# Slot attention with its way to the first score reordered: slot weights first, twelve tiles' statistics in the first steps, x in longer pieces, the second group turned later

## The chip, the cores and the metric

The kernel runs on 8 cores of one Trainium2 chip, two dies of four cores. Every core computes the shared slot attention for all 1024 tokens until its last iteration and writes its own 128 tokens at the end. The metric is the device time of the slowest core in microseconds, as a median over runs.

## The reference, cut to what matters

```python
def _L0_xattn_ref(slots, P, Wq, Wk, Wv, gru_wih, gru_whh, gru_bih, gru_bhh, slot_norm_w, input_norm_w):
    Pn = rmsnorm(P, input_norm_w)
    k_proj = Pn @ Wk.T
    v_proj = Pn @ Wv.T
    for _ in range(3):
        sn = rmsnorm(slots, slot_norm_w)
        q_proj = sn @ Wq.T
        scores = jnp.einsum('bkd,bmd->bkm', q_proj, k_proj) * SCALE
        attn = jax.nn.softmax(scores, axis=-2)
        attn = attn / (jnp.sum(attn, axis=-1, keepdims=True) + EPS)
        updates = jnp.einsum('bkm,bmd->bkd', attn, v_proj)
        slots = gru_cell(updates, slots, gru_wih, gru_whh, gru_bih, gru_bhh)
    return slots
x = x + jnp.tanh(g_xattn[0]) * _L0_xattn_ref(_layernorm(x), ctx_1024, ...)
...
```

Three further stages follow, a feed-forward part, a cross-attention and a second feed-forward part; the change doesn't touch them. x has 1024 rows of 128, ctx_1024 has 6404 rows of 128. The softmax of the slot attention runs over the slots, which are the 1024 rows of x, so their order among themselves does not matter.

## The kernel before, in words

The context's 6404 rows are 51 tiles of 128 rows (UT), in 13 groups of four (G, GT). Three iterations of slot attention run over the 51 tiles; in each step j of an iteration TensorE makes the scores of tile j + 3 (L789 to L791: high times high, high times low, low times high, in two halves of 512 slots), VectorE takes their maximum (L1109, in `shift`), ScalarE the exponentials (L974, `exps`) and the high half of the scaled rows (L980), VectorE the low half (L1133, called low values below), GpSimd the low half of the exponentials (L1080), and TensorE the values (L812, L819, L826).

What comes ahead of the first step, and the work of the first iteration that lies beside the steps, is in the class `Opening`. It has one function for each engine (`load` for the DMA queue of SyncE, `gpsimd`, `vector`, `tensor`, `scalar`), written out in the order in which that engine runs it, and one for the work beside step j (`gpsimd_step`, `vector_gap`, `tensor_step`, `scalar_gap`, `scalar_step`), which is set by tables: TURNS (step in which a group is turned), STATS (tiles whose statistics VectorE takes in a step), SQUARES, ROOTS, SCALES and LN_SCALES (steps of the scales of a chunk), CHUNKS (the tiles of one context load) and POOL_ROWS (the tiles whose rows GpSimd scales; ScalarE has the others). Engines wait for each other through semaphores, and each runs its own list in order.

The opening in data: x is loaded (L350), its statistics give two scales; the rows scaled with one of them (`xr`, L596 on ScalarE and L375 on GpSimd) are turned by TensorE (L536), copied out (L601 and L445) and multiplied with the product of the slot weights into the first query (L546, L548). That product needs slot_w turned (L539, L540), copied (L599), multiplied (L542) and copied with a scale (L604). The query is split into a high half (L611, ScalarE) and a low half (L451, VectorE). The context's tiles get statistics (L458, L461), squares (L467 to L469), roots (L621 to L623) and a scale (L479), their rows are scaled (L627, L381), turned (L560) and split (L632 high, L508 low, `low`). The x rows with the other scale (`xn`, L385 on GpSimd; slot rows below) become the slots later, in the steps of SLOTS. The product for the input gates (wvi, L551, copied at L616) is wanted at the end of the iteration. `keep_awake` (L61) lets TensorE multiply zeros; the opening begins with 24 of these fillers.

```python
CHUNKS = [(0, 8), (8, 20), (20, 36), (36, UT)]
    TURNS = {0: 2, 5: 3, **{9 + 4 * n: 4 + n for n in range(G - 4)}}
```

## Time and profile before

| | us |
|---|---|
| median of 3 runs (832.19 to 832.25) | 832.24 |
| the profiled execution | 832.17 |
| its span, core 3, the slowest | 830.5 |
| busy in the span: TensorE, VectorE, GpSimd, ScalarE | 803.9, 558.3, 490.0, 475.4 |

The profiled execution's own time is that of all eight cores from start to end; a span is from the first to the last instruction of one core, and every row of a trace counts from its start. TensorE is busy for 97% of the span. The 40 slices of the profile are 20.8 us each; the first one has TensorE at six tenths, the second at eight, and nearly all others at nine or more. The DMA engines are at eight tenths in the first two slices.

### The profile page before, as it was taken

How to read it: one execution, taken by the hardware profiler on the slowest of the kernel's cores; microseconds unless marked ns; L12 is line 12 of the kernel's file. 1: busy time of each engine (PE TensorE's matmuls, PEld its weight loads, DVE VectorE, ACT ScalarE, POOL GpSimd, SP SyncE). 2: the span in 40 equal slices, each digit the busy share in tenths (PEclk: the TensorE clock that was granted, in tenths of full speed). 3: DMA queues.
4: the chain of work that ended last, by engine and by line, in shares of the span. 5: the costliest groups of instructions: out<-in, count | busy, mean ns of one | idle time of the engine just before them, and what ended most of it. 6: DMA issues, size and time to landing. Idle time of an engine off the chain costs nothing. (4 is left out here: it accounts for less than half of the span.)

```text
span 830.5 us, 16776 instructions; the slowest of 8 cores (825.9 to 830.5 us)
## 1 busy us (share of the span) xinstructions
PE 803.9 (97%) x6157; PEld 489.2 (59%) x6157; DVE 558.3 (67%) x1215; ACT 475.4 (57%) x975; POOL 490.0 (59%) x603
## 2 busy tenths in 40 slices
PE   6899999999999999999999999999999999999998
PEld 3577677755777777445555766555444444444458
DVE  4889887767888888599984487783764466421133
ACT  3577777666666666689986645335334433444441
POOL 2788888835988888257860056445445555555630
PEclk8999999999999999999999999999999999999999
DMA  8800000000000000000005600000000000000000
GB/s 209 219 3 2 2 2 1 2 1 1 2 2 2 2 2 2 2 0 2 1 2 178 229 1 2 1 1 1 2 0 1 1 1 0 1 1 1 0 1 4
DMA packets 11410, 18.38 MB, mean 22 GB/s; under 512 B 960, under 2 KB 10688, under 8 KB 10816
## 3 DMA queue, kind: packets, MB, share of 16 engines
q1 hardware_dynamic: 11328, 17.32, 7.0%
q8 instruction: 48, 0.79, 0.4%
q14 instruction: 34, 0.28, 0.1%
HBM read 17.25 MB, written 0.07 MB: 21 GB/s over the span
## 5 line engine op out<-in xcount | busy, mean ns | idle before, releaser
L1776 POOL TENSOR_TENSOR x_exps_lo<-x_exps 128x512 f16<-128x512 f32 (+2 forms) x204 | 171.0, 841 | 180.5 <-ACT x_exps L1760 140.8
L1760 ACT ACTIVATE x_exps<-ps 128x512 f32<-128x512 f32 (+2 forms) x255 | 130.2, 512 | 181.3 <-PE ps L1690 180.9
L1080 POOL TENSOR_TENSOR slot_exps_lo<-slot_exps 128x1024 f16<-128x1024 f32 (+1 forms) x102 | 189.0, 1854 | 43.9 <-ACT slot_exps L974 43.2
L1109 DVE TENSOR_REDUCE slot_mx<-ps 128x1 f32<-128x1024 f32 x153 | 186.3, 1218 | 16.0 <-PE ps L791 13.2
L974 ACT ACTIVATE slot_exps<-ps,slot_nb 128x1024 f32<-128x1024 f32 x153 | 168.9, 1104 | 12.5 <-DVE slot_nb L1112 11.2
L1798 DVE TENSOR_REDUCE run_max<-ps 128x1 f32<-128x512 f32 (+1 forms) x208 | 130.2, 664 | 51.3 <-PE ps L1663 48.7
L789 PE MATMUL ps<-slot_qh,ctx_rms_t_hi 128*128 128x512 f16 x302 | 114.7, 380 | 5.1 <-ACT slot_exps L974 3.4
L980 ACT ACTIVATE slot_vh<-ctx_rows,slot_rec 128x129 f16<-128x129 f32 x153 | 61.7, 404 | 92.7 <-DVE slot_rec L1120 92.7
L790 PE MATMUL ps<-slot_ql,ctx_rms_t_hi 128*128 128x512 f16 x302 | 114.5, 379 | 0.0
L791 PE MATMUL ps<-slot_qh,ctx_rms_t_lo 128*128 128x512 f16 x302 | 114.5, 379 | 0.0
L1789 DVE TENSOR_TENSOR x_exps_lo<-x_exps 128x512 f16<-128x512 f32 (+1 forms) x51 | 33.3, 652 | 83.9 <-PE ps L1702 73.0
L1699 PE MATMUL ps<-x_exps,ctx_ln_rows 128*128 128x512 bf16 (+2 forms) x255 | 87.5, 343 | 0.0
L1700 PE MATMUL ps<-x_exps,ctx_ln_rows 128*128 128x512 bf16 (+2 forms) x255 | 87.1, 341 | 0.0
L1690 PE MATMUL ps<-q_shifted_hi,ctx_ln_t 128*128 128x512 f16 (+2 forms) x255 | 85.7, 336 | 0.0
L1702 PE MATMUL ps<-x_exps_lo,ctx_ln_rows 128*128 128x512 f16 (+2 forms) x255 | 85.3, 334 | 0.2 <-POOL x_exps_lo L1776 0.2
L1689 PE MATMUL ps<-q_shifted_lo,ctx_ln_t 128*128 128x512 f16 (+2 forms) x255 | 85.5, 336 | 0.0
L1688 PE MATMUL ps<-q_shifted_hi,ctx_ln_t 128*128 128x512 f16 (+2 forms) x255 | 85.3, 335 | 0.1
L1133 DVE SCALAR_TENSOR_TENSOR slot_vl<-ctx_rows,slot_rec,slot_vh 128x129 f16<-128x129 f32 x102 | 64.7, 635 | 26.7 <-ACT slot_vh L980 25.0
L819 PE MATMUL ps<-slot_vl,slot_exps 128*128 128x129 f16 x851 | 73.3, 221 | 1.4 <-DVE slot_vl L1133 1.3
L826 PE MATMUL ps<-slot_vh,slot_exps_lo 128*128 128x129 f16 x851 | 73.2, 221 | 1.1 <-POOL slot_exps_lo L1080 1.1
L812 PE MATMUL ps<-slot_vh,slot_exps 128*128 128x129 f16 x851 | 73.1, 221 | 0.0
L1663 PE MATMUL ps<-ctx_ln_t,q_hi 128*128 128x512 f16 (+1 forms) x208 | 69.3, 372 | 1.2 <-DVE run_max L1798 0.7
(262 smaller groups left out, 1200.8 us busy)
## 6 DMA issues: line engine op xcount, KB each, us to landing
ffn_w<-in_ffn_w SPq DMA_DIRECT2D x1, 6144.0 KB, 25.7
ffn_w<-in_ffn_w SPq DMA_DIRECT2D x1, 2176.0 KB, 13.6
ffn_w<-in_ffn_w SPq DMA_DIRECT2D x1, 2048.0 KB, 9.4
ctx_rows<-in_ctx SPq DMA_DIRECT2D x1, 1024.0 KB, 11.2
ctx_rows<-in_ctx SPq DMA_DIRECT2D x1, 896.0 KB, 10.8
ctx_rows<-in_ctx SPq DMA_DIRECT2D x1, 768.0 KB, 7.1
slot_w<-in_slot_w SPq DMA_DIRECT2D x1, 576.0 KB, 9.4
x_rows<-in_x SPq DMA_DIRECT2D x1, 512.0 KB, 7.4
```

The lines of the kernel that those rows point to most:

```text
L789: pe.matmul(o, k.pth[:, tile(j)], qh[:, half(h)], start=True, stop=False)
L790: pe.matmul(o, k.pth[:, tile(j)], ql[:, half(h)], start=False, stop=False)
L791: ins = pe.matmul(o, k.ptl[:, tile(j)], qh[:, half(h)], start=False, stop=True)
L974: act.activation(e[:, j % R, :].rearrange("p (h n) -> p h n", h=2), ps[:, b:b + 2, :], ACT.Exp, bias=nb[:, j % R, :], accum_out=sums[:, j ...
L1080: pool.tensor_tensor(el[:, q, at], e[:, q, at], top(e[:, q, at]), ALU.subtract).then_inc(el_ready, 1)
L1109: m_chain(dve.tensor_reduce(mx[:, q, :], ps[:, b:b + 2, :], AX.XY, ALU.max))
L1690: pe.matmul(o, k.n_t[:, j, 1, :], qh[:, b, w], start=False, stop=True).then_inc(s_ready, 1)
L1699: pe.matmul(o, k.n_rows[:, j, 0, :], eh, start=j == 0, stop=False)
L1700: pe.matmul(o, k.n_rows[:, j, 1, :], eh, start=False, stop=False)
L1760: act.activation(e[:, u % R, 0:w], ps[:, u % NSB, 0:w], ACT.Exp).then_inc(exp_done, 1)
L1776: pool.tensor_tensor(el[:, q, 0:w], e[:, q, 0:w], top(e[:, q, 0:w]), ALU.subtract).then_inc(pool_low, 1)
L1798: dve.tensor_reduce(runmax[:, h, g:g + 1], ps[:, bank(use), 0:keys], AX.X, ALU.max).then_inc(side_free, 1)
```

## The change

The loads: x goes in two pieces, tile 0 (the core's own rows) as before and the other seven tiles as 3.5 KB in a row for each partition (the rows are dealt to the tiles in another order, which the softmax allows). The first three of the nine blocks of slot_w follow, ahead of the context; the other six come last. The second context chunk, tiles 8 to 19, becomes two, 8 to 11 and 12 to 19.

TensorE turns and multiplies the slot weights ahead of the x rows, with nine fillers between. It turns group 0 between the two query products and group 1 after the scores of tile 0. The product for the input gates moves to step 46.

ScalarE copies the turned weights ahead of its second root of x and the product after its second x row. VectorE copies both halves of the turned x, and takes the statistics of tiles 8 to 11 ahead of the low query and those of 12 and 13 behind it; the rest of the third chunk, from tile 14, is taken in the first steps. GpSimd takes squares and scale of the second chunk, and the rows and the slot rows in another order.

```diff
-CHUNKS = [(0, 8), (8, 20), (20, 36), (36, UT)]
...
     TURNS = {0: 2, 5: 3, **{9 + 4 * n: 4 + n for n in range(G - 4)}}
     SLOTS = {3: 0, 44: 1}
-    STATS = {**{n: (20 + 3 * n, min(23 + 3 * n, 36)) for n in range(6)}, **{6 + n: (36 + n, 37 + n) for n in range(UT - 36)}}
-    SQUARES, ROOTS, SCALES = {5: 2, 20: 3}, {6: 2, 21: 3}, {7: 2, 22: 3}
-    LN_SCALES = {1: 0, 3: 1, 9: 2, 24: 3}
-    SMALL_STEP = 2
+    HEAD_STATS = 14
+    STATS = {**{n: (14 + 3 * n, min(17 + 3 * n, 36)) for n in range(8)}, **{8 + n: (36 + n, 37 + n) for n in range(UT - 36)}}
+    SQUARES, ROOTS, SCALES = {1: 2, 7: 3, 22: 4}, {2: 2, 8: 3, 23: 4}, {2: 2, 8: 3, 23: 4}
+    LN_SCALES = {1: 0, 3: 1, 5: 2, 10: 3, 25: 4}
+    SMALL_STEP = 4
     BANK = 7
     XR_BANK, W_BANK, Q_BANK = 4, 6, 0
-    POOL_ROWS = (1, 3, 6, 8, 9, 10, 11)
+    POOL_ROWS = (1, 3, 5, 7, 9, 11)
+    WVI_STEP = 46
     def __init__(self, k, scope, q):
...
     def rows_at(self, j):
+        if j == 3 or j == 4:
+            return self.tiles_of(3)[2 * (j - 3):2 * (j - 3) + 2]
         for step, g in self.TURNS.items():
-            if g >= 3 and 0 <= j - step + GT < len(self.tiles_of(g)):
+            if g >= 4 and 0 <= j - step + GT < len(self.tiles_of(g)):
                 return self.tiles_of(g)[j - step + GT:j - step + GT + 1]
         return ()
...
     def load(self, sp, a):
         k = self.k
-        sp.dma_start(k.x[:, :, :], a["x"].rearrange("(i p) d -> p i d", p=P)).then_inc(k.ld_x, 16)
+        sp.dma_start(k.x[:, 0, :], a["x"][0:P, :]).then_inc(k.ld_x, 16)
+        sp.dma_start(k.x[:, 1:TT, :], a["x"][P:T, :].rearrange("(p i) d -> p i d", i=TT - 1)).then_inc(k.ld_x, 16)
+        sp.dma_start(k.slot_w[:, 0:3 * D], a["slot_w"][:, 0:3 * D]).then_inc(k.ld_slot_w, 16)
         body = a["ctx"][0, 0:FULL * P, :].rearrange("(p j) d -> p j d", j=FULL)
         for c, (lo, hi) in enumerate(CHUNKS):
             hi = min(hi, FULL)
             sp.dma_start(k.rows[:, lo:hi, 0:D], body[:, lo:hi, :]).then_inc(k.ld_ctx[c], 16)
             if c == 0:
-                sp.dma_start(k.slot_w[:, :], a["slot_w"]).then_inc(k.ld_slot_w, 16)
                 for dst, name in zip((k.cols, k.gates, k.cent, k.bias_e, k.rout), self.SMALL):
                     sp.dma_start(dst[:, :], a[name]).then_inc(k.ld_small, 16)
         sp.dma_start(k.rows[:, FULL, 0:D], a["ctx"][0, M - P:M, :]).then_inc(k.ld_ctx[-1], 16)
+        sp.dma_start(k.slot_w[:, 3 * D:9 * D], a["slot_w"][:, 3 * D:9 * D]).then_inc(self.w_rest, 16)
...
-        for c in range(2):
-            pool.wait_ge(self.scaled, c + 1)
-            for j in self.POOL_ROWS:
-                if self.chunk_of(j) == c:
-                    pool.tensor_scalar(k.rows[:, j, 0:D], k.rows[:, j, 0:D], self.rms_v[:, j:j + 1], 1.0,
-                                       ALU.mult, ALU.mult).then_inc(self.rows_pool, 1)
-            if c == 0:
-                for i in range(TT):
-                    pool.tensor_scalar(self.xn[:, i, :], k.x[:, i, :], self.x_sc[:, 0, i:i + 1], self.x_sc[:, 1, i:i + 1],
-                                       ALU.mult, ALU.add).then_inc(self.xn_ready, 1)
+        pool.wait_ge(self.scaled, 1)
+        self.rows_beside(pool, 0)
+        self.squares_beside(pool, 1)
+        self.slot_rows(pool, range(0, 2))
+        self.scales(pool, chain, 1)
+        pool.wait_ge(self.scaled, 2)
+        self.rows_beside(pool, 1)
+        self.slot_rows(pool, range(2, TT))
+
+    def rows_beside(self, pool, c):
+        rows = self.k.rows
+        for j in self.POOL_ROWS:
+            if self.chunk_of(j) == c:
+                pool.tensor_scalar(rows[:, j, 0:D], rows[:, j, 0:D], self.rms_v[:, j:j + 1], 1.0,
+                                   ALU.mult, ALU.mult).then_inc(self.rows_pool, 1)
+
+    def slot_rows(self, pool, tiles):
+        for i in tiles:
+            pool.tensor_scalar(self.xn[:, i, :], self.k.x[:, i, :], self.x_sc[:, 0, i:i + 1], self.x_sc[:, 1, i:i + 1],
+                               ALU.mult, ALU.add).then_inc(self.xn_ready, 1)
...
-        dve.wait_ge(k.ld_x, 16)
+        dve.wait_ge(k.ld_x, 32)
...
         dve.wait_ge(k.ld_small, 16 * len(self.SMALL))
         dve.tensor_scalar(k.win_s[:, :], k.cols[:, C_WIN:C_WIN + 1], SLOT_SCALE, None, ALU.mult).then_inc(self.win_ready, 1)
-        self.scales(dve, chain, 0)
+        for h in range(2):
+            dve.wait_ge(self.xr_turned, h + 1)
+            dve.tensor_scalar(q.t[0][:, half(h)], k.ps[:, self.XR_BANK + h, :], 1.0, None, ALU.mult).then_inc(self.xr_copied, 1)
+            if h == 0:
+                self.scales(dve, chain, 0)
         dve.wait_ge(k.ld_ctx[1], 16)
-        self.stats(dve, 8, 10)
-        dve.wait_ge(self.xr_turned, 2)
-        dve.tensor_scalar(q.t[0][:, half(1)], k.ps[:, self.XR_BANK + 1, :], 1.0, None, ALU.mult).then_inc(self.xr_last, 1)
-        self.stats(dve, 10, 20)
-        self.squares(dve, 1)
+        self.stats(dve, 8, 12)
         dve.wait_ge(self.win_ready, 1)
         for h in range(2):
             dve.wait_ge(self.q_high, h + 1)
             dve.scalar_tensor_tensor(out=q.ql[:, half(h)], in0=k.ps[:, self.Q_BANK + h, :], scalar=k.win_s[:, :],
                                      in1=q.qh[:, half(h)], op0=ALU.mult, op1=ALU.subtract).then_inc(q.low, 1)
-        self.low(dve, 0)
-        self.scales(dve, chain, 1)
+            if h == 0:
+                self.low(dve, 0)
+        dve.wait_ge(k.ld_ctx[2], 16)
+        self.stats(dve, 12, self.HEAD_STATS)
     def stats(self, dve, lo, hi):
...
+        pe.wait_ge(k.ld_slot_w, 16)
+        pe.transpose(ps[:, self.W_BANK, 0:D], w[:, 0:D], k.ident[:, :])
+        pe.transpose(ps[:, self.W_BANK, D:2 * D], w[:, 2 * D:3 * D], k.ident[:, :]).then_inc(self.w_turned, 1)
+        keep_awake(k, pe, self.Q_BANK, 5)
+        pe.wait_ge(self.wt_ready, 1)
+        pe.matmul(ps[:, self.W_BANK, 0:D], self.wqv_t[:, 0:D], w[:, D:2 * D], start=True, stop=True).then_inc(self.w_ps, 1)
+        keep_awake(k, pe, self.Q_BANK, 4)
         for h in range(2):
             pe.wait_ge(self.xr_act, 2 * h + 2)
...
-        pe.transpose(ps[:, self.W_BANK, D:2 * D], w[:, 2 * D:3 * D], k.ident[:, :]).then_inc(self.w_turned, 1)
-        pe.wait_ge(self.wt_ready, 1)
-        pe.matmul(ps[:, self.W_BANK, 0:D], self.wqv_t[:, 0:D], w[:, D:2 * D], start=True, stop=True).then_inc(self.w_ps, 1)
-        keep_awake(k, pe, self.Q_BANK, 3)
         pe.wait_ge(self.w_copied, 1)
         pe.wait_ge(self.xr_copied, 1)
         pe.matmul(ps[:, self.Q_BANK, :], k.wqk[:, :], q.t[0][:, half(0)], start=True, stop=True).then_inc(self.q_ps, 1)
-        pe.wait_ge(self.xr_last, 1)
+        self.turn(pe, 0)
+        pe.wait_ge(self.xr_copied, 2)
         pe.matmul(ps[:, self.Q_BANK + 1, :], k.wqk[:, :], q.t[0][:, half(1)], start=True, stop=True).then_inc(self.q_ps, 1)
-        self.turn(pe, 0)
-        self.turn(pe, 1)
-        pe.matmul(ps[:, self.W_BANK, 0:3 * D], self.wqv_t[:, D:2 * D], w[:, 3 * D:6 * D], start=True, stop=True).then_inc(self.w_ps, 1)
-        keep_awake(k, pe, self.XR_BANK, 4)
+        keep_awake(k, pe, self.XR_BANK, 3)
...
+        elif j == self.WVI_STEP:
+            pe.wait_ge(self.w_rest, 16)
+            pe.matmul(self.k.ps[:, self.BANK, 0:3 * D], self.wqv_t[:, D:2 * D], self.k.slot_w[:, 3 * D:6 * D], start=True, stop=True).then_inc(self.w_ps, 1)
...
+        act.wait_ge(self.w_turned, 1)
+        act.activation(self.wqv_t[:, :], ps[:, self.W_BANK, 0:2 * D], ACT.Copy).then_inc(self.wt_ready, 1)
...
-        act.wait_ge(self.w_turned, 1)
-        act.activation(self.wqv_t[:, :], ps[:, self.W_BANK, 0:2 * D], ACT.Copy).then_inc(self.wt_ready, 1)
-        act.wait_ge(self.xr_turned, 1)
-        act.activation(q.t[0][:, half(0)], ps[:, self.XR_BANK, :], ACT.Copy).then_inc(self.xr_copied, 1)
-        act.wait_ge(self.w_ps, 1)
-        act.wait_ge(k.ld_small, 16 * len(self.SMALL))
-        act.activation(k.wqk[:, :], ps[:, self.W_BANK, 0:D], ACT.Copy, scale=k.cols[:, C_WSLOT:C_WSLOT + 1]).then_inc(self.w_copied, 1)
+            if i == 2:
+                act.wait_ge(self.w_ps, 1)
+                act.wait_ge(k.ld_small, 16 * len(self.SMALL))
+                act.activation(k.wqk[:, :], ps[:, self.W_BANK, 0:D], ACT.Copy, scale=k.cols[:, C_WSLOT:C_WSLOT + 1]).then_inc(self.w_copied, 1)
         self.roots(act, 0)
         act.wait_ge(self.scaled, 1)
-        self.scaled_rows(act, [j for j in range(8) if j not in self.POOL_ROWS])
+        self.scaled_rows(act, (0, 2))
...
-        self.high(act, 0)
+            if h == 0:
+                self.high(act, 0)
+        self.scaled_rows(act, (4, 6))
         self.roots(act, 1)
+        act.wait_ge(self.scaled, 2)
+        self.scaled_rows(act, (8, 10))
         self.high(act, 1)
-        act.wait_ge(self.w_ps, 2)
-        act.activation(k.wvi[:, :], ps[:, self.W_BANK, 0:3 * D], ACT.Copy, scale=k.cols[:, C_WIN:C_WIN + 1]).then_inc(self.w_copied, 1)
...
+        if j == self.WVI_STEP + 3:
+            act.wait_ge(self.w_ps, 2)
+            act.activation(self.k.wvi[:, :], self.k.ps[:, self.BANK, 0:3 * D], ACT.Copy, scale=self.k.cols[:, C_WIN:C_WIN + 1]).then_inc(self.w_copied, 1)
...
+                    if not it and j == 0:
+                        opening.turn(pe, 1)
...
-                    pe.wait_ge(opening.xr_copied, 1)
-                    pe.wait_ge(opening.xr_last, 1)
-                    pe.wait_ge(opening.w_copied, 2)
+                    pe.wait_ge(opening.xr_copied, 2)
+                    pe.wait_ge(opening.w_copied, 1)
...
+                    pe.wait_ge(opening.w_copied, 2)
```

TensorE from its 24 fillers to the first score; xr and the slot weights' product are named ctx_ln_rows and slot_wqk here, the turned x slot_exps. Before:

```order
L536 MATMUL ps<-ident,ctx_ln_rows 128x128 [waits xr_pool,xr_act,ident]
L536 MATMUL ps<-ident,ctx_ln_rows 128x128 x3
L536 MATMUL ps<-ident,ctx_ln_rows 128x128 [waits xr_pool,xr_act]
L536 MATMUL ps<-ident,ctx_ln_rows 128x128 x3
L539 MATMUL ps<-ident,slot_w 128x128 [waits ld_slot_w]
L540 MATMUL ps<-ident,slot_w 128x128
L542 MATMUL ps<-slot_w,slot_wqv_t 128x128 [waits sw_wt]
L61 MATMUL ps<-zero_h 128x512 x3
L546 MATMUL ps<-slot_exps,slot_wqk 128x512 [waits xr_copied,sw_copied]
L548 MATMUL ps<-slot_exps,slot_wqk 128x512 [waits xr_last]
L560 MATMUL ps<-ident,ctx_rows 128x128 [waits c_rows_pool,c_rows_act]
L560 MATMUL ps<-ident,ctx_rows 128x128 x3
```

Now:

```order
L551 MATMUL ps<-ident,slot_w 128x128 [waits ld_slot_w,ident]
L552 MATMUL ps<-ident,slot_w 128x128
L61 MATMUL ps<-zero_h 128x512 x5
L555 MATMUL ps<-slot_w,slot_wqv_t 128x128 [waits sw_wt]
L61 MATMUL ps<-zero_h 128x512 x4
L561 MATMUL ps<-ident,ctx_ln_rows 128x128 [waits xr_pool,xr_act]
L561 MATMUL ps<-ident,ctx_ln_rows 128x128 x3
L561 MATMUL ps<-ident,ctx_ln_rows 128x128 [waits xr_pool,xr_act]
L561 MATMUL ps<-ident,ctx_ln_rows 128x128 x3
L565 MATMUL ps<-slot_exps,slot_wqk 128x512 [waits xr_copied,sw_copied]
L577 MATMUL ps<-ident,ctx_rows 128x128 [waits c_rows_pool,c_rows_act]
L577 MATMUL ps<-ident,ctx_rows 128x128 x3
```

The weights' two turns and product stand ahead of the eight turns of x, group 0 is turned between the query products, and group 1 and the gates' product are no longer in the opening.

VectorE from the second half of the opening to the first maximum. Before:

```order
L461 BN_AGGR ctx_mv<-ctx_stats 128x2 [waits c_stats] x2
L445 TENSOR_SCALAR slot_exps<-ps 128x512 [waits xr_turned]
L458 BN_STATS ctx_stats<-ctx_rows 128x6 x10
L461 BN_AGGR ctx_mv<-ctx_stats 128x2 [waits c_stats] x10
L467 TENSOR_TENSOR ctx_msq<-ctx_mv 128x12 [waits c_aggr]
L468 TENSOR_SCALAR ctx_msq<-ctx_mv 128x12 [waits pro_dve]
L469 SCALAR_TENSOR_TENSOR ctx_msq<-ctx_msq,ctx_mv 128x12
L451 SCALAR_TENSOR_TENSOR slot_ql<-ps,win_scaled,slot_qh 128x512 [waits pro_q_high,win_ready]
L451 SCALAR_TENSOR_TENSOR slot_ql<-ps,win_scaled,slot_qh 128x512 [waits pro_q_high]
L508 SCALAR_TENSOR_TENSOR ctx_rms_t_lo<-ps,ctx_rms_t_hi 128x512 [waits c_pth]
L479 TENSOR_SCALAR ctx_rms_v<-ctx_root_recips 128x12 [waits c_roots]
L1109 TENSOR_REDUCE slot_mx<-ps 128x1 [waits sm_s]
```

Now:

```order
L497 TENSOR_SCALAR ctx_rms_v<-ctx_root_recips 128x8 [waits c_roots]
L459 TENSOR_SCALAR slot_exps<-ps 128x512 [waits xr_turned]
L476 BN_STATS ctx_stats<-ctx_rows 128x6 [waits ld_ctx1]
L476 BN_STATS ctx_stats<-ctx_rows 128x6 x3
L479 BN_AGGR ctx_mv<-ctx_stats 128x2 [waits c_stats] x4
L467 SCALAR_TENSOR_TENSOR slot_ql<-ps,win_scaled,slot_qh 128x512 [waits pro_q_high,win_ready]
L526 SCALAR_TENSOR_TENSOR ctx_rms_t_lo<-ps,ctx_rms_t_hi 128x512 [waits c_pth]
L467 SCALAR_TENSOR_TENSOR slot_ql<-ps,win_scaled,slot_qh 128x512 [waits pro_q_high]
L476 BN_STATS ctx_stats<-ctx_rows 128x6 [waits ld_ctx2]
L476 BN_STATS ctx_stats<-ctx_rows 128x6
L479 BN_AGGR ctx_mv<-ctx_stats 128x2 [waits c_stats] x2
L1135 TENSOR_REDUCE slot_mx<-ps 128x1 [waits sm_s]
```

Ahead of the low query there are the statistics of four tiles where there were those of twelve; the squares over twelve tiles have gone from VectorE, and the low half of group 0 stands between those of the query.

GpSimd behind its four x rows, up to the first low exponentials. Before:

```order
L381 TENSOR_SCALAR ctx_rows<-ctx_rows,ctx_rms_v 128x128 [waits c_scaled]
L381 TENSOR_SCALAR ctx_rows<-ctx_rows,ctx_rms_v 128x128 x2
L385 TENSOR_SCALAR ctx_ln_rows<-x_rows,n_scale 128x128 x8
L381 TENSOR_SCALAR ctx_rows<-ctx_rows,ctx_rms_v 128x128 [waits c_scaled]
L381 TENSOR_SCALAR ctx_rows<-ctx_rows,ctx_rms_v 128x128 x3
```

Now:

```order
L396 TENSOR_SCALAR ctx_rows<-ctx_rows,ctx_rms_v 128x128 [waits c_scaled]
L396 TENSOR_SCALAR ctx_rows<-ctx_rows,ctx_rms_v 128x128 x3
L419 TENSOR_SCALAR ctx_msq<-ctx_mv 128x4 [waits c_aggr]
L420 TENSOR_TENSOR ctx_msq<-ctx_mv 128x4
L421 TENSOR_TENSOR ctx_msq<-ctx_msq,ctx_mv 128x4 [waits pro_pool]
L422 TENSOR_SCALAR ctx_msq<-ctx_msq 128x4 [waits pro_pool]
L401 TENSOR_SCALAR ctx_ln_rows<-x_rows,n_scale 128x128 x2
L497 TENSOR_SCALAR ctx_rms_v<-ctx_root_recips 128x4 [waits c_roots]
L396 TENSOR_SCALAR ctx_rows<-ctx_rows,ctx_rms_v 128x128 [waits c_scaled]
L396 TENSOR_SCALAR ctx_rows<-ctx_rows,ctx_rms_v 128x128
L401 TENSOR_SCALAR ctx_ln_rows<-x_rows,n_scale 128x128 x6
```

The eight slot rows are split into two and six, the six now stand last, and the squares and the scale of the second chunk are GpSimd's.

## Rows read from the trace of the kernel before

**Rows 1.** spans and mean granted clock of cores 0 and 3
```profile
core 0: 827.1 us, clock 0.996
...
core 3: 830.5 us, clock 0.996
```

**Rows 2.** core 3 in order of time: start, length, engine, line, work, [idle before]
```profile
8.20 1.65 DVE L422 BATCH_NORM_STATS2 n_stats<-x_rows 128x6 f32<-128x128 f32 x8 [6.72 <-DMA x_rows<-in_x]
...
11.43 0.87 DVE L458 BATCH_NORM_STATS2 ctx_stats<-ctx_rows 128x6 f32<-128x128 f32 x4
...
12.74 1.65 ACT L596 ACTIVATE ctx_ln_rows<-x_rows,n_rms_scale 128x128 f32<-128x128 f32 x4 [0.72 <-DVE n_rms_scale L436]
...
13.83 1.97 PE L536 MATMUL ps<-ident,ctx_ln_rows 128*128 128x128 f32 x8 [5.50 <-POOL ctx_ln_rows L375]
...
14.50 0.14 DVE L440 TENSOR_SCALAR win_scaled<-cols_sb 128x1 f32<-128x1 f32 x1
...
17.53 0.37 ACT L604 ACTIVATE slot_wqk<-ps,cols_sb 128x128 f32<-128x128 f32 x1 [0.39 <-PE ps L542]
...
18.42 1.02 PE L546 MATMUL ps<-slot_exps,slot_wqk 128*128 128x512 f32 x2
...
18.59 1.57 ACT L627 ACTIVATE ctx_rows<-ctx_rows,ctx_rms_v 128x128 f32<-128x128 f32 x5 [0.24 <-DVE ctx_rms_v L479]
...
19.08 0.66 DVE L445 TENSOR_SCALAR slot_exps<-ps 128x512 f32<-128x512 f32 x1
19.65 2.02 DVE L458 BATCH_NORM_STATS2 ctx_stats<-ctx_rows 128x6 f32<-128x128 f32 x10
19.70 3.45 POOL L385 TENSOR_SCALAR ctx_ln_rows<-x_rows,n_scale 128x128 f32<-128x128 f32 x8
...
20.75 1.04 PE L560 MATMUL ps<-ident,ctx_rows 128*128 128x128 f32 x8
...
21.62 0.81 PE L551 MATMUL ps<-slot_w,slot_wqv_t 128*128 128x384 f32 x2
...
22.90 1.40 DVE L451 SCALAR_TENSOR_TENSOR slot_ql<-ps,win_scaled,slot_qh 128x512 f16<-128x512 f32 x2
...
24.95 0.39 PE L789 MATMUL ps<-slot_qh,ctx_rms_t_hi 128*128 128x512 f16 x1 [1.66 <-DVE ctx_rms_t_lo L508]
...
26.46 1.23 DVE L1109 TENSOR_REDUCE slot_mx<-ps 128x1 f32<-128x1024 f32 x1 [1.48 <-PE ps L791]
...
27.91 1.11 ACT L974 ACTIVATE slot_exps<-ps,slot_nb 128x1024 f32<-128x1024 f32 x1 [3.35 <-DVE slot_nb L1112]
...
29.20 1.90 POOL L1080 TENSOR_TENSOR slot_exps_lo<-slot_exps 128x1024 f16<-128x1024 f32 x1 [2.71 <-ACT slot_exps L974]
...
31.12 0.62 PE L812 MATMUL ps<-slot_vh,slot_exps 128*128 128x129 f16 x8
```

**Rows 3.** core 0 in order of time, VectorE's first two waits for loads
```profile
4.68 1.65 DVE L422 BATCH_NORM_STATS2 n_stats<-x_rows 128x6 f32<-128x128 f32 x8 [3.19 <-DMA x_rows<-in_x]
...
8.34 0.87 DVE L458 BATCH_NORM_STATS2 ctx_stats<-ctx_rows 128x6 f32<-128x128 f32 x4 [0.35 <-DMA ctx_rows<-in_ctx]
```

**Rows 4.** TensorE's waits on core 3, 60 to 180 us: sum, times, longest
```profile
PE ps L819 <- DVE slot_vl L1133: 1.1, 1, 1.1
PE ps L826 <- POOL slot_exps_lo L1080: 1.1, 1, 1.1
```

**Rows 5.** core 3, first context load: its issue, and size and us to landing
```profile
1.30 0.56 SPq L354 DMA_DIRECT2D ctx_rows<-in_ctx  x1
...
ctx_rows<-in_ctx SPq DMA_DIRECT2D x1, 512.0 KB, 8.5
```

**Rows 6.** bytes moved in GB/s, 40 slices of core 3's span
```profile
GB/s 209 219 3 2 2 2 1 2 1 1 2 2 2 2 2 2 2 0 2 1 2 178 229 1 2 1 1 1 2 0 1 1 1 0 1 1 1 0 1 4
```

**Rows 7.** core 3 in order of time, low values of one step
```profile
89.61 2.07 DVE L1133 SCALAR_TENSOR_TENSOR slot_vl<-ctx_rows,slot_rec,slot_vh 128x129 f16<-128x129 f32 x1 [0.54 <-ACT slot_vh L980]
```

**Rows 8.** core 6 in order of time, the first query product
```profile
14.36 1.91 PE L546 MATMUL ps<-slot_exps,slot_wqk 128*128 128x512 f32 x2
```

11 lines of the change are left out of this document (5 added, 6 removed).

## The prediction

> **What bounds the kernel now.** First I read the spans of the cores. Their clocks agree, but core 3 ends 3.4 us after core 0 [rows 1]. So something early or late differs by core, and I looked for it in the order of time at the start. Core 3 gets x at 8.20 [rows 2]; core 0 has the same x at 4.68 [rows 3]. Everything behind follows: VectorE's statistics of x, ScalarE's scaled x rows at 12.74, the query products at 18.42, the first score at 24.95, the first maximum at 26.46, the first exponential at 27.91, the first values at 31.12 [rows 2]. From there to the end of the first slot iteration the list of TensorE's waits between 60 and 180 us holds two entries, 1.1 us each [rows 4]. So TensorE bounds everything after 31.12, and before it a chain over five engines and the loads does. A microsecond cut from that chain is a microsecond of the whole, provided TensorE finds its operands in the steps that follow. The profiled execution took 832.17 us, span 830.5, so 1.7 lie around the span; it stands 0.07 under the median of 832.24, and the sum below is made against it.
>
> **The chain in the new order.** I count from S, the start of ScalarE's scaled x rows (12.74). The old first maximum is at S + 13.72. The new chain, all durations from rows 2:
> - TensorE turns the x rows from S + 1.09. VectorE is free after the scaled input weight, 14.50 + 0.14, S + 1.90, and copies half 0 (0.66) to S + 2.56. It used to be ScalarE's job, and stood there behind the weights' copy.
> - The product of the slot weights no longer stands behind the x rows: its copy (0.37) lies between ScalarE's second and third x row, to about S + 1.2. It used to end at 17.90, S + 5.16. This is the greatest single saving.
> - The first query product can start at about S + 2.65 and takes 1.02: S + 3.7. ScalarE meanwhile finishes its x rows and roots. The old distance from the end of the weights' copy to the first scaled context row is 0.7, so with 2.0 us for four x rows and that copy, these rows start at S + 2.8; two of them (0.31 each) fit before S + 3.7. The high half of the query (0.69, as the product) ends at S + 4.45.
> - TensorE turns group 0 in half of 1.04, then makes the second product: S + 5.3; its high half ends at S + 6.0. The high half of group 0 (0.6) fits between.
> - VectorE: second copy to S + 3.5, then statistics of four tiles: four tenths of 2.02 and their aggregates, about 1.15: S + 4.65. Then low query half 0 (0.70), low of group 0 (0.7, the same shape) and low query half 1 (0.70): S + 6.7. The old order had the statistics, aggregates and squares from 19.65 to 22.90, 3.2 us, ahead of these three.
> - The second half of score 0 follows, as half of 24.95 to 26.46 plus its start: the first maximum is at **S + 7.55**. Saving 13.72 - 7.55 = **6.2 us**.
>
> From the first maximum to the first values I leave the old 4.66 (26.46 to 31.12): TensorE waits there for the exponential, and the turn of group 1 (0.5), now between scores 0 and 1, delays the second maximum by about 0.4 but not the first exponential.
>
> **Where S goes.** VectorE takes the first context load before it scales x, so S is the later of x + 4.54 (8.20 to 12.74) and context + 1.31 (11.43 to 12.74). On core 3 the first context load is issued at 1.30 and lands 8.5 later, at 9.8 [rows 5]; on core 0 it lands at 8.34, and VectorE waits for it [rows 3]. Now 192 KB of slot weights pass ahead of it; at the 209 GB/s of the first slice [rows 6] this is 0.9 us. Bounds for the landing: 9.3 to 12.4 (the latest that 11.43 allows, plus 0.9); I take 10.7, from core 3's own row. S is then 12.0 if x lands by 7.4. x is bounded by 4.68 and 8.20; with seven tiles in 3.5 KB pieces, nearly those of the context load, I take it under 7.4. Term **-0.7** (bounds -2.1 and +1.0). The small tables, now wanted at S + 0.8 and not at 14.50, cost 0 to 1.6; I take 0, as 390 KB less lie ahead of them.
> The Trainium skill, DMA: Bandwidth & Descriptors, Specifications, puts the smallest transfer for full rate at 512 B, which the old x pieces have already; by that rule longer pieces give nothing, the term is 0 and the sum 0.7 smaller. Core 0, whose x lands at 4.68 in such pieces, agrees with it [rows 3].
> ScalarE's copy of the turned weights stands ahead of its second root of x. TensorE's 24 fillers, still ahead of the turn, can hold it up only if x is early; on core 3 it fills a wait. Cost 0.
>
> **What the steps pay.** The product for the input gates (0.81 in rows 2, 0.65 until the next matmul there) moves from the idle opening into step 46, onto TensorE's full row: **+0.7**; bounds 0.6 and 0.8. Its copy at step 49 is ScalarE's, which idles there; its load, queued last of the context, has over 100 us.
> GpSimd gets two new things into the first steps: squares and scales of tiles 12 to 19, some 1.4 us of small operations (estimate), and six of the eight slot rows (of 3.45, so 2.6) between S + 8.2 and S + 10.8. The first low exponentials (1.90 each) used to start 1.3 after the exponential (29.20 and 27.91); now about 1.8 after, as the first exponential starts at S + 9.0. A VectorE operation that meets one of them may be held to its end: the low values at 89.61 take 2.07 [rows 7], and TensorE waits 1.1. VectorE has three tiles of statistics in eight steps, not six. Bounds 0 and three such waits; I take **+1.0**.
> The other wait of 1.1 [rows 4] is for low exponentials, GpSimd being late in step 24, which holds the scales of the last chunk and a low context row. These scales move to step 25, which has no such row: **-0.9**, bounds 0 and -1.1.
>
> Sum: 832.2 - 6.2 - 0.7 + 0.7 + 1.0 - 0.9 = **826.1 us**.
>
> **Rivals.**
> - *Pieces do nothing.* x stays at 8.20 on core 3, S stays 12.74: 826.8. For it: core 0. Against it: core 3 itself, where the same pieces take 3.5 us longer. 0.15. The Trainium skill's rule on 512 B, above, would have it this way.
> - *Loads come early everywhere.* x at 4.7 and context at 9.3: S = 10.6, another 1.4 off: 824.7. For it: core 0 has x so early now [rows 3]. Against: all cores draw at once. 0.15.
> - *TensorE falls to its lower level.* In the old order it idles 5.5 us ahead of the x rows, and on core 6 a first query product takes 1.91 instead of 1.02 [rows 2, 8]. Now weights and nine fillers fill that hole, but waits stay between them. At half the 2.4 GHz the two products and turns cost 2 us: 828.1. Late small tables give nearly the same. 0.12. The Trainium skill, TensorE: Matmul & The Clock Gate, Part 1, has activity release the clock and idle time throttle it; by that the new fillers speak against this rival.
> - *GpSimd holds VectorE in every early step: slower.* Eight steps carry three statistics and a low exponential of 1.90. If each holds the low values as at 89.61, TensorE loses 1.1 in each, 8.8 in place of my 1.0: 833.9. It decides from seven such steps on. Against it: the low values already follow or lie beside low exponentials in the old steps, and no wait is left there. 0.04.
> - *The gain is mostly given back*, half the steps held and the clock low as well: 831.5. 0.05.
>
> **How the numbers follow.** The forecast has 0.49; its own range is 824.3 to 828.0. The range to 8 in 10 takes in early loads and the low clock with a part of the bounds: 823.8 to 829.2. A measurement of this kernel tells 0.2% (1.7 us) from no change, so all cases but the last two are faster: 0.91; same 0.04, slower 0.05.
>
> **What would show it.** In the new profile's slowest core: scaled x rows near 12.0; the weights' copy before the third x row; first query product within 2.8 of the rows; first maximum 7.5 after them, near 19.6, and first values near 24.2; a granted clock at its full level throughout the opening; less than 1.5 us of TensorE waits in the first ten steps; no 1.1 wait for low exponentials around step 25; cores 0 and 3 closer together than 3.4 us. A first maximum over 9 us behind the x rows, TensorE waits of over 3 us in the steps, or x rows after 13.5 would make the forecast wrong, each in its own term.

## The result, and the profile after

| us | before | changed |
|---|---|---|
| median | 832.25 of 5 | 829.63 of 5 |
| executions compared | 832.19 to 832.62 | 827.83, 828.05, 828.18, 829.63 |
| ratio, 95% interval | | 0.9952, 0.9937 to 0.9968 |
| the profiled execution | 832.17 | 829.63 |
| its slowest span | 830.5 | 827.7 |

Executions in which a die was held at a lower clock for a long stretch are left out of every ratio (here 968.0 and 875.83), and cores that a trace shows at a clock of 0.81 for a shorter stretch, mostly from 805 us to the end at a cost of some 2 to 4 us, are not read. The median of 829.63 counts those two and not the 828.18.

By the ratio the change takes 832.24 to 828.2. That is faster by more than the 0.2% that the prediction asks for, and 2.1 over the forecast of 826.1. It is inside the wide range (823.8 to 829.2) and 0.2 above the forecast's own range (824.3 to 828.0).

The cores of the changed kernel's profiled execution:

```profile
core 0: 824.8 us, clock 1.000
...
core 2: 822.6 us, clock 1.000
core 3: 825.9 us, clock 0.998
...
core 5: 824.0 us, clock 1.000
...
core 7: 827.7 us, clock 0.996
```

Before, cores 0 and 3 were 3.4 us apart at equal clocks [rows 1]. Now they are 1.1 apart, but the slowest core is 5.1 behind the fastest, and the two slowest have less than the full clock. The way to the first values on core 3, from the timeline (start, duration, engine, line, operation):

```profile
7.14 1.64 DVE L438 BATCH_NORM_STATS2 n_stats<-x_rows 128x6 f32<-128x128 f32 x8 [5.65 <-DMA x_rows<-in_x]
...
11.66 0.88 ACT L618 ACTIVATE ctx_ln_rows<-x_rows,n_rms_scale 128x128 f32<-128x128 f32 x2 [0.72 <-DVE n_rms_scale L452]
...
12.45 0.35 ACT L623 ACTIVATE slot_wqk<-ps,cols_sb 128x128 f32<-128x128 f32 x1
...
14.32 1.10 PE L565 MATMUL ps<-slot_exps,slot_wqk 128*128 128x512 f32 x2
...
19.24 1.22 DVE L1135 TENSOR_REDUCE slot_mx<-ps 128x1 f32<-128x1024 f32 x1 [0.31 <-PE ps L815]
...
23.90 0.50 PE L836 MATMUL ps<-slot_vh,slot_exps 128*128 128x129 f16 x6
```

Against [rows 2] x lands 1.06 earlier (8.20 to 7.14), the scaled x rows start 1.08 earlier (12.74 to 11.66), the first query product stands 2.66 behind them and the first maximum 7.58, where it was 13.72. The order is not all of that difference, since TensorE's clock had a part in the old 13.72. These are the windows from 12 to 18 us on core 3, before and now (length of the stretch; busy time of TensorE, its weight loads, VectorE, ScalarE and GpSimd, with instructions; granted clock; DMA share; GB/s):

```profile
12.00:18.00 6.00, 3.70 (x14) 2.68 (x15) 2.58 (x20) 3.01 (x9) 1.75 (x4) 0.50 0.87 216
...
12.00:18.00 6.00, 4.63 (x21) 2.28 (x22) 5.67 (x25) 5.15 (x16) 4.48 (x14) 1.00 1.01 256
```

Before, all eight cores fell to the half clock near 11 to 13 us and stayed there for 3 to 7 us; now only core 7 falls in the opening. What this is worth follows under the experiments.

First values come at 23.90, not 31.12. So 7.2 us are gained on core 3 by 24 us, and its span is only 4.6 shorter. From the first values to the end core 3 took 830.5 - 31.12 = 799.4 before, and takes 825.9 - 23.90 = 802.0 now; cores 1, 2 and 5 take 799.8 to 799.9. Where the other 2.2 go shows in the windows around 425 us, core 3 ahead of core 1:

```profile
425.00:430.00 5.00, 4.14 (x18) 2.41 (x19) 2.20 (x7) 2.32 (x8) 1.26 (x3) 0.66 0.00 0
```

```profile
425.00:430.00 5.00, 4.72 (x42) 3.66 (x44) 2.19 (x8) 3.17 (x8) 0.96 (x3) 1.00 0.01 3
```

Core 3 gets 18 matmuls into the stretch in which core 1 gets 42; for about 3.4 us its clock is at the half level. Four cores have this fall (3, 4, 6, 7), four don't. Ahead of it TensorE waits at the end of the last slot iteration, for ScalarE's copy of a turned context row. The list of waits from 410 to 436 has one entry, alike on all cores (total, times, longest, in us):

```profile
PE ps L61 <- ACT ctx_ln_t L986: 2.3, 1, 2.3
```

Before, the same wait lasts 1.7 on all eight cores, and no core's clock falls there. The difference comes from VectorE. It pauses once in that iteration, on all cores at the same instruction: before at 390.6 on core 3, between a reciprocal and its next operation:

```profile
390.43 0.16 DVE L1120 RECIPROCAL slot_rec<-slot_sums 128x1 f32<-128x1 f32 x1
390.81 0.55 DVE L1123 TENSOR_TENSOR slot_exps_lo<-slot_exps 128x128 f16<-128x128 f32 x1 [0.22 <-issue]
391.29 1.21 DVE L1109 TENSOR_REDUCE slot_mx<-ps 128x1 f32<-128x1024 f32 x1
```

and now at 420.4:

```profile
420.27 0.15 DVE L1138 TENSOR_SCALAR slot_nb<-slot_mx 128x1 f32<-128x1 f32 x1
420.70 0.16 DVE L1146 RECIPROCAL slot_rec<-slot_sums 128x1 f32<-128x1 f32 x1 [0.28 <-PE ps L850]
420.78 0.51 DVE L1149 TENSOR_TENSOR slot_exps_lo<-slot_exps 128x128 f16<-128x128 f32 x1
421.21 1.21 DVE L1135 TENSOR_REDUCE slot_mx<-ps 128x1 f32<-128x1024 f32 x1
```

In both kernels two maxima stand 2.17 or 2.18 apart at that place, not the usual 1.4 or 1.6. (Counted from the iteration's first, they are the 23rd and 24th of 51 before, and the 47th and 48th now. The expectations and the text below count two lower, and call the second of the pair the 22nd and the 46th.) The second gap is listed as a wait for TensorE's L850, which takes the low exponentials' values; that matmul started at 420.26 and the list of VectorE's waits has no other wait for it in the iteration, so I read the gap as the same kind of pause. At 390.6 TensorE pays for it with a wait of 0.4 in the steps behind; at 420.4 hardly a step is left, and it joins the last wait. From first maximum to last values the iteration is 77.6 us long either way (core 3 before, core 1 after, whose clock holds). Only the single long idle is new, and with it the fall.

Core 7 has a second fall, in the opening. Its slot weights land late, and TensorE idles twice, with few fillers between; its first query product takes 2.04, not 1.10, and its first maximum stands 9.15 behind the scaled x rows (11.91), not 7.58:

```profile
9.08 0.30 PE L551 MATMUL ps<-ident,slot_w 128*128 128x128 f32 x1 [0.90 <-DMA slot_w<-in_slot_w]
...
13.00 0.63 PE L561 MATMUL ps<-ident,ctx_ln_rows 128*128 128x128 f32 x4 [1.35 <-POOL ctx_ln_rows L381]
...
14.56 2.04 PE L565 MATMUL ps<-slot_exps,slot_wqk 128*128 128x512 f32 x2
```

In the first iteration the waits of TensorE add up to nearly as much as before. From 24 to 180 us, on core 3:

```profile
PE ps L843 <- DVE slot_vl L1159: 2.0, 5, 0.5
```

That is 2.0 for the low values in place of 1.1, and none for the low exponentials in place of 1.1 [rows 4]. The list does not hold the whole price. From the first values to the first maximum of the second iteration core 3 takes, before and now:

```profile
31.12:193.23 162.11, 159.70 (x1630) 112.89 (x1629) 130.08 (x292) 113.38 (x248) 122.38 (x128) 1.00 0.04 13
...
23.90:187.18 163.28, 161.20 (x1632) 113.30 (x1631) 132.97 (x304) 114.70 (x253) 124.75 (x138) 1.00 0.09 26
```

The first iteration is 1.2 longer. The stages behind the last iteration give 0.7 of it back: 396.5 before on core 3, 395.8 now on cores 1 and 5. The change does not touch them; 0.3 of it is a wait of TensorE for VectorE's `run_max` that comes twice and not three times, the rest stays open.

### The profile page after: what moved, and what is told of

It is laid out like the page before. It is cut to its first block and busy times, and to the rows that moved or that the text cites. A ratio compares the mean times of both kernels' runs of the same rounds, so it can differ in the third digit from the quotient of the medians.

```text
span 827.7 us, 16806 instructions; the slowest of 8 cores (822.6 to 827.7 us)
## 1 busy us (share of the span) xinstructions
PE 806.9 (97%) x6162; PEld 489.9 (59%) x6162; DVE 560.0 (68%) x1212; ACT 475.2 (57%) x978; POOL 493.1 (60%) x616
## 5 line engine op out<-in xcount | busy, mean ns | idle before, releaser
L1000 ACT ACTIVATE slot_exps<-ps,slot_nb 128x1024 f32<-128x1024 f32 x153 | 168.6, 1102 | 11.1 <-DVE slot_nb L1138 9.7
L1159 DVE SCALAR_TENSOR_TENSOR slot_vl<-ctx_rows,slot_rec,slot_vh 128x129 f16<-128x129 f32 x102 | 66.8, 655 | 25.0 <-ACT slot_vh L1006 23.4
L850 PE MATMUL ps<-slot_vh,slot_exps_lo 128*128 128x129 f16 x851 | 73.3, 221 | 0.0
```

The source lines that it names most:

```text
L1000: act.activation(e[:, j % R, :].rearrange("p (h n) -> p h n", h=2), ps[:, b:b + 2, :], ACT.Exp, bias=nb[:, j % R, :], accum_out=sums[:, j ...
```

## Experiments

Only the profiled execution of a run has a trace. The runs were made on several chips, each beside the kernel before, so they are compared with each other by their ratios to it.

**Fillers ahead of the last idle (e1_end_fillers).**

```diff
+                        if j == UT - 5:
+                            for _ in range(6):
+                                pe.matmul(ps[:, ACC, :], k.zero_h[:, 0:P], k.zero_h[:, :], start=False, stop=False, skip_group_check=True)
```

> The changed kernel with six zero products (512 columns each, 0.22 us apiece, added onto the sums) in front of TensorE's wait at the end of the last slot iteration, where it idles 2.3 us on all cores and the granted clock then falls to half for about 4 us on cores 3, 4, 6 and 7. Theory A (the length of that idle decides, and the fall costs about 1.9 us on the cores that have it): the idle shrinks to about 1.0, no core falls there, the slowest core of an execution ends 1 to 2 us earlier, about 826.3 us, unless the opening costs a core its clock. Theory B (the falls are the chip's own, whatever the idle): the same number of cores falls, time 827.8 to 828.2 as the changed kernel. Theory C (the fillers lie on the path there): 1.3 us slower.

```profile
PE ps L61 <- ACT ctx_ln_t L989: 1.0, 1, 1.0
```

The idle is 1.0 and no core of the profiled execution falls, though VectorE's pause is still at the 46th maximum. The five executions took 826.95 to 829.73 (ratio 0.9959, 0.9946 to 0.9972). The one in which all clocks are 1.000 took 826.95; the other four had two or four cores at a mean of 0.995 or 0.996, which in the profiled one is the 0.81 stretch on die 0. Its die 1 ends at 822.6 to 824.7. The fall is gone, as theory A says; the time of 826.3 was not shown, and the ratio is no better than the changed kernel's 0.9952.

**VectorE's stream shifted by four and by twelve instructions (e2_shift_4, e3_shift_12).**

```diff
+        for i in range(12):
+            dve.memset(self.pad[:, i:i + 1], 0.0)
         dve.wait_ge(k.ld_x, 32)
```

> The changed kernel with four tiny memsets on VectorE while it waits for x, so that everything behind them stands four instructions later in its stream. In the kernel before VectorE pauses at 390.8 (22nd maximum of the last iteration) on all cores, in the changed kernel at 420.4 (46th), and TensorE's wait at the end is 1.7 and 2.3. Theory D (the pause hangs on the position in VectorE's stream): the pause sits at another maximum on all eight cores; where it is not among the last five of the iteration, TensorE's wait at the end is 1.7 and no core's clock falls: about 826.2 us. Theory E (the pause hangs on the steps' own work): it stays at the 46th maximum, the wait stays 2.3, time as the changed kernel, 827.8 to 828.2.

> As the run with four memsets, with twelve. Theory D: the pause moves again, to a maximum that differs from both. Theory E: the 46th maximum, wait 2.3, time as the changed kernel.

With four, the gap of 2.17 is at the 22nd maximum and a smaller one at the 45th and 46th; the last idle is 2.2, and five cores fall. Nine executions took 828.82 to 831.46, ratio 0.9982 (0.9972 to 0.9992); two more (896.53 and 954.62) are left out. So the pause did move, and one still stood among the last steps. With twelve, no such gap is left in the last iteration:

```profile
PE ps L61 <- ACT ctx_ln_t L989: 1.7, 1, 1.7
```

```profile
core 0: 822.3 us, clock 1.000
core 1: 823.9 us, clock 1.000
...
core 7: 823.8 us, clock 1.000
```

All eight cores keep their clock and end within 1.6 us of each other. Three executions took 825.73, 825.74 and 826.07 (a fourth, 912.82, is left out); the ratio is 0.9926 (0.991 to 0.9942), whose interval still meets that of the changed kernel (0.9937 to 0.9968). From first values to end a core takes 799.6 to 800.3 (core 3: 823.5 - 23.63). Theory D holds: the pause depends on what stands ahead in VectorE's list. This is the fastest version that I have, and it computes nothing else than the changed kernel.

**The same twelve in the kernel before (e8_before_shift_12).**

> The kernel before with the same twelve memsets ahead of its wait for x, where VectorE is idle. Theory N (the memsets help only where they move VectorE's pause out of the last steps): before has that pause at the 22nd maximum and no fall of the clock at the end, so nothing is to be had; 831.5 to 832.5 wherever the pause goes, unless it lands in the last steps, which would lengthen the idle to 2.3 and give falls there, 833 to 834. Rival O (they help by themselves, anywhere): 830 or less.

Nine executions give a ratio of 0.9999 (0.9989 to 1.0009); a tenth, 971.77, is left out. The gaps move (to the 20th and, small, the 43rd maximum), the last idle stays 1.7, and no core falls there. The memsets are worth nothing by themselves, as theory N says.

The trace of this run also tells what the low clock in the opening costs, since it holds the old order and one core, core 2, keeps its full clock there. That core:

```profile
9.61 1.65 ACT L599 ACTIVATE ctx_ln_rows<-x_rows,n_rms_scale 128x128 f32<-128x128 f32 x4 [1.14 <-DVE n_rms_scale L439]
...
13.89 1.10 PE L549 MATMUL ps<-slot_exps,slot_wqk 128*128 128x512 f32 x2
...
22.60 1.22 DVE L1112 TENSOR_REDUCE slot_mx<-ps 128x1 f32<-128x1024 f32 x1 [1.48 <-PE ps L794]
```

The first query product stands 4.28 behind the scaled rows and the first maximum 12.99. On the seven cores that fall it is 5.79 to 5.85 and 13.69 to 13.78. So of the old 13.72 some 0.7 was the clock, by one core in one trace, about half of the 1.5 that the query product loses.

**The idle made longer without a pause (e9_shift_longer_idle).** On top of the twelve memsets:

```diff
+                        if j == UT - 3:
+                            act.wait_ge(nt_ps, UT)
+                            for n in range(2):
+                                act.activation(ps[:, 5, 256:512], k.zero_h[:, 0:256], ACT.Copy).then_inc(idle_pad, 1)
+                                act.wait_ge(idle_pad, n + 1)
                         turned_ln(ln_turn(it, j - 3))
```

> The changed kernel with the twelve memsets (no pause of VectorE in the last steps, TensorE's idle there 1.7, no fall of the clock, 825.9 us), and two copies of 256 zeros on ScalarE ahead of the last turned context row's copy, which is what TensorE waits for: its idle becomes 2.2 to 2.5 without any pause of VectorE. Theory A (the length of the idle decides): the granted clock falls to half behind it on some cores, 2 to 5 of 8 in an execution, which end about 2 us later than the added 0.6; time 827.8 to 828.6. Rival P (the falls came with VectorE's pause): no falls, 826.3 to 826.6.

```profile
PE ps L61 <- ACT ctx_ln_t L990: 2.6, 1, 2.6
```

```profile
425.00:430.00 5.00, 3.78 (x15) 1.85 (x15) 1.12 (x3) 2.49 (x7) 0.79 (x2) 0.66 0.00 0
```

The second row is core 3's window. Six of eight cores fall, the idle being 2.6 on all; the profiled execution took 828.62. The other three (848.57 to 853.72) are left out, so there is no ratio. Rival P, that the falls came with VectorE's pause, is out: VectorE did not pause, and the clock fell.

All profiled executions together, by the length of that idle:

| idle, us | kernels | cores that fell |
|---|---|---|
| 2.6 | e9 | 6 of 8 |
| 2.2 to 2.3 | changed, its repeat e11, e2, e4 | 17 of 32 |
| 1.7 | before, e3, e5, e6, e7, e8, e12 | 0 of 56 |
| 0.4 to 1.0 | e1, e10 | 0 of 16 |

**The changed kernel again, and fillers in both places (e11_changed_again, e10_shift_fillers).**

> The changed kernel itself on the same chip as the two others: 827.8 to 829.7, 2 to 5 cores of 8 with a granted clock of 0.998 or less, in the profiled execution with the fall behind the idle of 2.3 near 425 us.

> The changed kernel with the twelve memsets, six zero products ahead of the last idle, and eight fillers in place of four behind the product of the slot weights in the opening, where the profiled core 7 of the changed kernel fell to the lower clock. Theory Q (each only guards against a fall): time 825.6 to 826.1 as with the memsets alone, first maximum 7.6 behind the scaled x rows. Rival R (the fillers in the opening hold up the turn of the x rows): 0.3 to 0.9 longer.

Neither time can be compared: all five executions with the fillers (849.9 to 851.12) and four of five of the repeat (850.84 to 852.33; the fifth took 830.47) had cores at a mean clock of 0.957 to 0.965, and so had executions of the kernel before on that chip. In the trace of the repeat five cores fall at 425 behind an idle of 2.3, as in the first one; no core falls in the opening. With both fillers and the memsets the last idle is 0.4 to 0.5, and the die with the full clock ends at 822.1 to 824.2. The eight fillers in the opening put the first maximum up to 0.45 later behind the scaled rows (7.58 to 8.03), so rival R is half right. Whether they guard the opening was not shown: neither this trace nor that of the twelve memsets alone has a fall there.

**Six tiles' statistics back in the opening (e4_stats_back).** HEAD_STATS 20, STATS from tile 20 on.

> The changed kernel with the statistics of tiles 14 to 19 again in the opening, ahead of the first maximum, and six fewer in the early steps (two tiles' worth of steps less). Theory F (VectorE is the chain's last link, each tile's statistics there costs 0.25 to 0.29 us): the first maximum comes 1.5 us later behind the scaled x rows, 9.1 in place of 7.6, and first values too; the time is 1.0 to 1.5 us longer, the early steps giving back at most 0.5. Rival G (TensorE or ScalarE holds the first maximum, VectorE has slack): first maximum moves by under 0.5 and the time by under 0.5.

On core 7:

```profile
11.44 0.88 ACT L618 ACTIVATE ctx_ln_rows<-x_rows,n_rms_scale 128x128 f32<-128x128 f32 x2 [0.73 <-DVE n_rms_scale L452]
...
20.11 1.19 DVE L1135 TENSOR_REDUCE slot_mx<-ps 128x1 f32<-128x1024 f32 x1
```

The first maximum is 8.67 behind the rows on all eight cores, 1.1 later, not 1.5: VectorE had some slack there (0.31 ahead of the maximum in the changed kernel). The steps give back 0.4 to 0.7: cores 7 and 4, which do not fall, take 799.4 and 799.1 from the first values to the end, not 799.8. So the move is worth 0.4 to 0.7 net on such a core. TensorE waits 2.1 for the first exponential near 21 us, where the changed kernel's core 3 waits 1.0, and behind that the clock falls on cores 0, 5 and 6. The mechanism of theory F holds. Its time was not shown: four executions took 827.21 to 832.31 (ratio 0.9961, 0.9946 to 0.9976), with 0.81 stretches among them, and two (856.72 and 967.46) are left out.

**x in short pieces again (e5_shift_old_x).** With the memsets; tiles 1 to 7 as `(i p)`.

> The changed kernel with the twelve memsets (825.9 us, no core's clock falls), and x's tiles 1 to 7 loaded in 512-byte pieces as the kernel before does. Theory H (long pieces bring x earlier on the cores where it is late): scaled x rows start at 11.55 at the latest with long pieces; with short ones x lands at up to 8.2 on the slow cores and they start there at 12.5 to 12.9, so 826.7 to 827.2, and the cores spread by 3 us. Rival I (pieces of 512 bytes are as good): no later than 11.6, time 825.7 to 826.1.

x lands between 5.86 and 9.23 by core, against 5.48 to 7.01 in e3, the scaled rows start at up to 13.76 against 11.55, and the cores end from 822.3 to 826.2. Core 6, where x is late, also falls to the half clock in the opening and ends at 828.8:

```profile
8.80 1.64 DVE L441 BATCH_NORM_STATS2 n_stats<-x_rows 128x6 f32<-128x128 f32 x8 [7.17 <-DMA x_rows<-in_x]
...
16.39 2.05 PE L568 MATMUL ps<-slot_exps,slot_wqk 128*128 128x512 f32 x2
```

Five executions took 827.73 to 830.52, ratio 0.9963 (0.995 to 0.9976), where e3 has 0.9926. So the long pieces are worth 2 to 3 us here. The Trainium skill, DMA: Bandwidth & Descriptors, Specifications, sets the smallest transfer for full rate at 512 B, which the short pieces meet, and by it they would lose nothing. Core 4's 5.86 could stand for that; core 0's 9.23 in the same trace can't, and the measurement decides.

**Slot weights behind the first context load (e6_shift_slot_w_late).**

> The changed kernel with the twelve memsets, and the slot weights' load issued behind the first context load instead of ahead of it. Theory J (the weights must be turned before ScalarE's roots of x, so their early load carries the gain of the chain): they land 1 to 2 us later, TensorE waits for them, ScalarE's roots and scaled x rows start 0.5 to 1.5 later, and the time is 0.5 to 1.5 longer. Rival K (the load has slack, and ahead of the context it only delays the statistics): the rows start at the same time or up to 0.5 earlier, time 825.3 to 826.0.

Three executions took 826.17 to 827.53, ratio 0.9938 (0.9921 to 0.9954); a fourth, 968.33, is left out. TensorE waits 0.4 to 1.5 for the weights on six cores; where x is early ScalarE then waits for the turned weights ahead of its roots (1.17 on core 3), and the scaled rows start up to 0.7 later behind x (core 3: 6.15 and 11.35, 5.20 apart, not 4.52). By the ratios that is 1.0 us over e3, the size that theory J gives, but the two intervals overlap.

**The last scales back in step 24 (e7_shift_scales_24).**

```diff
-    LN_SCALES = {1: 0, 3: 1, 5: 2, 10: 3, 25: 4}
+    LN_SCALES = {1: 0, 3: 1, 5: 2, 10: 3, 24: 4}
```

> The changed kernel with the twelve memsets, and the last chunk's layer-norm scales back in step 24, which also holds a context row of GpSimd. Theory L (the wait of 1.1 for the low exponentials hangs on these two in one step): the wait of about 1.1 us for GpSimd's low exponentials is back near 96 us, time 0.9 to 1.1 longer, 826.8 to 827.0. Rival M (GpSimd's earlier squares have changed its phase): no such wait, time 825.7 to 826.1.

```profile
PE ps L853 <- POOL slot_exps_lo L1109: 1.2, 1, 1.2
PE ps L846 <- DVE slot_vl L1162: 0.5, 1, 0.5
```

The wait is back, and takes the place of one for the low values, which were 1.0 in two in this stretch (60 to 180). That is theory L for the wait, but not for its price. From the first maximum to that of the second iteration four cores read (0, 1, 3, 6) take 168.4 to 168.6, and 168.3 to 168.4 with the memsets alone: the step costs 0.16, not 0.9 to 1.1. The four executions took 826.65 to 827.55 (ratio 0.9941, 0.9924 to 0.9957, against 0.9926, with overlapping intervals). The rest of that difference has other grounds in the trace: on its slowest core, core 6, the scaled rows start at 11.96, where 11.55 was the latest in e3, and TensorE waits 0.6 for the feed-forward weights.

**The slot weights' turn and product behind the x rows again (e12_shift_weights_last).**

> The changed kernel with the twelve memsets, and the slot weights' turn, product and two copies again behind the x rows, on TensorE and on ScalarE, as the kernel before has them; everything else as changed. Theory S (taking them off the chain is the greatest single saving): the first query product starts 5.0 to 5.4 behind the scaled x rows in place of 2.65; as VectorE gets its four tiles' statistics done meanwhile, the first maximum comes 1.5 to 2.5 later than S + 7.57, and the time is 827.3 to 828.4. Rival T (VectorE is the last link and hides it): under 1.0 later, time under 826.8.

On core 3, whose scaled x rows start at 10.47:

```profile
14.71 1.13 PE L567 MATMUL ps<-slot_exps,slot_wqk 128*128 128x512 f32 x2 [0.46 <-ACT slot_wqk L624]
...
20.20 1.23 DVE L1136 TENSOR_REDUCE slot_mx<-ps 128x1 f32<-128x1024 f32 x1 [0.31 <-PE ps L816]
```

The first query product stands 4.24 behind the rows, not 5.0 to 5.4: my figure came from cores at the half clock, and here no core falls in the opening (at the full clock the old order gave 4.28 in e8). The first maximum stands 9.73 behind them, 2.16 later than in e3. The cores without the 0.81 stretch end at 824.0 to 826.1, against 822.3 to 823.9. Nine executions, with lowered mean clocks of 0.995 or 0.996 on at least one core in each, took 829.87 to 831.38 (ratio 0.998, 0.997 to 0.999), more than theory S gives; a tenth, 867.18, is left out. Theory S holds in its mechanism.

## Why the prediction was right, and where it was not

**What bounds the kernel.** Right. The chain to the first values bounds the opening, and then TensorE: in e12 the first values come 2.15 later behind the scaled rows, and from them to the end the six cores without the 0.81 stretch take 799.5 to 800.3, as with the memsets alone.

**The chain, -6.2.** Measured -6.14 on core 3 (13.72 to 7.58), with the weights' copy between the second and third x row and the query product at 2.66, as worked out. Seven of eight cores now have 7.57 or 7.58; before, they had 12.90 to 13.75. The number is right to the tenth, its cause only in part. I took the old distance as it stood, at the half clock (eight turns in 1.97, where half of them take 0.63 now), and gave the new steps their lengths at the full clock, without a term for the clock's coming back. By e8 that is some 0.7 of the 6.1, and it came because seven of eight cores keep their clock now; the order gives about 5.4. Two parts undone alone cost 2.16 (e12) and 1.1 (e4); the others, the squares and the copies among them, were not taken apart.

**Where S goes, -0.7.** Measured -1.08 on core 3, and -0.8 for the latest core (11.96). x landed at 7.14 (I had under 7.4), the small tables cost nothing. But I let the context load decide, landing at 10.7; on core 3 VectorE begins its statistics at 10.36 without a wait, and S stands 4.52 behind x, as before. So x alone decided there, and that the two bounds nearly agreed was luck. That it is the pieces is shown by e5; the rival of the 512 bytes is out. Early loads everywhere did not come: the four cores that had x at 4.7 to 4.8 now have it at 6.0 to 7.4, and x now comes at 6.0 to 7.4 on all eight.

**What the steps pay.** +0.7 + 1.0 - 0.9 = +0.8 forecast. Measured +1.2 over the first iteration. Its parts do not come out as I had them: the listed waits went from 2.2 to 2.0 and the product is about 0.65 of TensorE's work, which leaves 0.7 that no wait of the list shows. The term of -0.9 was mis-sized: the wait of 1.1 is gone, but putting the scales back costs 0.16 (e7), as other waits shrink in exchange. That cores 1, 2 and 5 take only 0.4 longer behind the first values than core 3 did before is due to the 0.7 that comes back behind the last iteration, which I had not expected.

**The step that failed** is in the first part: that TensorE bounds everything behind 31.12, so that what the opening gains the whole gains. On a core whose clock holds it nearly does: core 5 ends at 824.0, which is 830.5 less 0.8 for S and 6.1 for the chain, plus 0.4 behind the first values. The version with twelve memsets takes 825.7 to 826.1 against my 826.1; after the terms above, that this agrees so closely is in part luck. But I took 400 us of work that the change does not touch as unchanged. Its length is; its waits are not. VectorE's pause moved from the 22nd to the 46th maximum, idles of 0.4 and 1.7 became one of 2.3, and behind it about half of the cores lose 1.6 to 2.2 us (17 of 32 in the four traces with such an idle). As the slowest core counts, one core is enough. No rival held this, and "a granted clock at its full level throughout the opening" looked at the wrong place for the fall, though it named what the opening's gain hangs on in part.

**The lower-level rival** (0.12, 828.1) came true on core 7, with 1.6 for my 2, in one trace; in those of e1, e2, e3, e7, e9, e10 and e11, which have the same loads, no core falls ahead of the first maximum. Its 828.1 even meets the measured 828.2, but for another cause: the fall at 425 us. I had read the low clock of the old order off core 6 alone; core 3, the one I counted on, was at half from 12 to 18 us. The Trainium skill, TensorE: Matmul & The Clock Gate, Part 1, has activity release the clock and idle time throttle it. The fillers went in where TensorE had idled 5.5, and seven of eight cores keep their clock in the opening, which agrees; so does the table of idles above. What I did not do was to ask where else a long idle stands.

**Slower rivals.** GpSimd did not hold VectorE for 1.1 in every step: TensorE's longest wait for the low values is 0.5, and there are five.

## What to carry to other kernels

When a long idle of the busiest engine stands anywhere in a kernel, look at it even if the change is far away: a shift of a few instructions on another engine can lengthen it, and a lower clock behind it costs more than the wait. Compare the granted clock by windows on every core, not the mean of the slowest one, and split a span at a milestone (here the first values) to see on which side the time went. A few fillers ahead of such a wait took the fall away in both traces that have them (e1, e10), though a shorter time was not shown with them. And before counting an old stretch as the price of its order, read the granted clock in it: a part of it can be the clock.
